# The last 16 rows of the contraction: their three products stacked in the partitions of one matmul

## The edit

The three 16-row products of chunk 19 become one matmul with 80 partitions. The host copies the 16 rows of `adj` and of the features three times into the fourth tile, at partitions 0, 32 and 64, with zeros between. ScalarE rounds all four tiles, VectorE makes the low part of the copy at partition 64 in place, and of the features at partition 0, in place too. The chunk then has 2 x 3 full matmuls and the stacked one: 7 instead of 9. The stacked matmul reads `a_hi`, so in this step `a_hi_used` is raised after the products with `a_lo`, and the stacked one comes last. The chunk's load grows from three tiles to four. For the second pass's features of chunk 19, GpSimd clears the fourth tile and ScalarE writes the three copies. The tensors `feat` are declared one by one instead of as one array.

```diff
-def rows_of(k):
+TAIL = (N - (NB - 1) * R) % P
+STACK = (0, 32, 64)
+STACKED = STACK[-1] + TAIL
...
-        self.rows = rows_of(k)
-        self.tiles = len(self.rows)
-        self.width = self.tiles * self.cols
+        self.tail = k == NB - 1
+        self.tiles = C // 2 if self.tail else C
+        self.width = C * self.cols
+        self.summed = (C - 1 if self.tail else C) * self.cols
...
-                sp.dma_start(raw[:, st.slot, 0:st.width], src[:, 0:st.width]).then_inc(raw_loaded[st.slot], 16)
+                sp.dma_start(raw[:, st.slot, 0:st.width], src).then_inc(raw_loaded[st.slot], 16)
...
+            pool.wait_ge(chunk_used, step_at(1, NB - 1, OLD_ITEM[NB - 1]).g + 1)
+            nc.gpsimd.memset(feat_f32[H2_LO[NB - 1]][:, C - 1], 0.0).then_inc(stack_cleared, 1)
...
                 if st.s >= SPLIT:
-                    act.wait_ge(a_hi_used, st.s - SPLIT + 1)
-                    act.wait_ge(a_lo_ready, st.s - SPLIT + 1)
+                    old = split_steps[st.s - SPLIT]
+                    act.wait_ge(a_hi_used, old.s + 1)
+                    act.wait_ge(a_lo_ready, old.s + 1)
+                    if old.tail:
+                        act.wait_ge(chunk_used, old.g + 1)
...
+                    if n == NB - 1:
+                        act.wait_ge(stack_cleared, 1)
+                        for low in STACK:
+                            last = nc.scalar.activation(
+                                h2_target(n)[low:low + TAIL, C - 1], h2_target(n)[0:TAIL, C - 2], ACT.Copy,
+                                scale=x1d[0:TAIL, C * F + C - 2:C * F + C - 1])
...
+                if c.k == NB - 1:
+                    tiles = slice(0, C // 2)
+                    nc.vector.tensor_tensor(feat[c.hi][0:TAIL, C - 1], feat_f32[c.lo][0:TAIL, C - 1],
+                                            feat[c.hi][0:TAIL, C - 1].bitcast(f32), ALU.subtract)
...
+                width, n = st.tiles * st.cols, st.cols
+                if st.tail:
+
+                    low = (slice(STACK[2], STACK[2] + TAIL), st.s % SPLIT, slice(3 * n, 4 * n))
+                    nc.vector.tensor_tensor(a_hi[low], raw[STACK[2]:STACK[2] + TAIL, st.slot, 3 * n:4 * n],
+                                            a_hi[low].bitcast(f32), ALU.subtract)
...
-                last.then_inc(a_hi_used, 1)
+                if not st.tail:
+                    last.then_inc(a_hi_used, 1)
                 pe.wait_ge(a_lo_ready, st.s + 1)
                 for out_, lo, hi, opens, closes in made:
-                    for t, rows in enumerate(st.rows):
-                        last = nc.tensor.matmul(out_, feat[0:rows, hi, t], low[0:rows, t * n:t * n + n],
-                                                start=False, stop=closes and t == st.tiles - 1)
+                    for t in range(st.tiles):
+                        last = nc.tensor.matmul(out_, feat[hi][:, t], low[:, t * n:t * n + n],
+                                                start=False, stop=closes and not st.tail and t == C - 1)
+                if st.tail:
+                    last.then_inc(a_hi_used, 1)
+                    for out_, lo, hi, opens, closes in made:
+                        last = nc.tensor.matmul(out_, feat[hi][0:STACKED, C - 1], high[0:STACKED, 3 * n:4 * n],
+                                                start=False, stop=closes)
                 last.then_inc(chunk_used, 1)
```

More of the change, by code:

```diff
@@ L308, in norms @@
                             act.wait_ge(chunk_used, step_at(1, NB - 1, OLD_ITEM[n]).g + 1)
-                        for c in range(C):
+                        for c in range(C if n < NB - 1 else C - 1):
                             last = nc.scalar.activation(h2_target(n)[:, c], x1d[:, c * F:(c + 1) * F], ACT.Relu,
@@ L427, in sum_chunk @@
                         dve.wait_ge(rows_summed, st.b)
-                    nc.vector.tensor_tensor(here, raw[:, first.slot, 0:st.width], raw[:, st.slot, 0:st.width],
+                    nc.vector.tensor_tensor(here, raw[:, first.slot, 0:st.summed], raw[:, st.slot, 0:st.summed],
                                             ALU.add).then_inc(summed, 2)
@@ L431, in sum_chunk @@
                 dve.wait_ge(summed, st.g)
-                nc.vector.tensor_tensor(here, here, raw[:, st.slot, 0:st.width], ALU.add).then_inc(summed, 1)
+                nc.vector.tensor_tensor(here, here, raw[:, st.slot, 0:st.summed], ALU.add).then_inc(summed, 1)
                 if st.pos == NB - 1:
@@ L572, in multiply @@
                     for out_, lo, hi, opens, closes in made:
-                        for t, rows in enumerate(st.rows):
-                            last = nc.tensor.matmul(out_, feat_f32[0:rows, lo, t], raw[0:rows, st.slot, t * n:t * n + n],
-                                                    start=opens and t == 0, stop=closes and t == st.tiles - 1)
+                        for t in range(C):
+                            last = nc.tensor.matmul(out_, feat_f32[lo][:, t], raw[:, st.slot, t * n:t * n + n],
+                                                    start=opens and t == 0, stop=closes and t == C - 1)
                     last.then_inc(chunk_used, 1)
@@ L654, with stacked @@
     from concourse.bass_utils import run_bass_kernel_spmd
+    def stacked(tiles):
+        for low in STACK:
+            tiles[NB - 1, low:low + TAIL, C - 1] = tiles[NB - 1, 0:TAIL, C - 2]
+        return tiles
     def rows(a):
@@ L659, in rows @@
         padded[:N] = np.asarray(a)
[L660 removed]
+        return stacked(np.ascontiguousarray(padded.reshape(NB, C, P, F).transpose(0, 2, 1, 3)))
     def columns(a):
@@ L673, in blocks @@
         out[:N] = a[lo:hi].T
-        return np.ascontiguousarray(out.reshape(NB, C, P, hi - lo).transpose(0, 2, 1, 3)).reshape(NB, P, -1)
+        return stacked(np.ascontiguousarray(out.reshape(NB, C, P, hi - lo).transpose(0, 2, 1, 3))).reshape(NB, P, -1)
     arrays = {
```

36 lines of the change are left out of this document (17 added, 19 removed).

## The program it belongs to

```
h = relu(layernorm(x));  x1 = x + relu(adj @ (item @ Wi.T + bi) + h @ Wu.T + bu)
h2 = relu(layernorm(x1));  d = rowsum(adj) ** -0.5
out = x1 + (d * (adj @ (d * h2))) @ W.T + b
```

## The kernel as it stood

| | us |
|---|---|
| median of three runs (lowest, highest) | 2368.87 (2363.96, 2370.43) |
| the profiled execution | 2365.57 |
| its span | 2363.7 |
| TensorE busy | 2340.8 (99%) |
| VectorE busy | 2110.3 (89%) |
| ScalarE busy | 1039.2 (44%) |

### Its profile

The page is one execution under the profiler, slowest core; times in us unless marked ns, Lnnn a source line. Parts: engine busy times, 40 slices in busy tenths (PEclk is TensorE's granted clock), DMA queues, the critical chain, the costliest instruction groups (busy, mean ns, idle before and its releaser), DMA issues.

```text
span 2363.7 us, 24607 instructions
## 1 busy us (share of the span) xinstructions
PE 2340.8 (99%) x9544; PEld 1703.7 (72%) x9544; DVE 2110.3 (89%) x1719; ACT 1039.2 (44%) x847; POOL 0.7 (0%) x7
## 2 busy tenths in 40 slices
PE   8999999999999999999999999999999999999999
PEld 4555566666777777777777777778788778888887
DVE  7999999999999989899899899898888888888887
ACT  2133232333343343333333333334766666666665
POOL 0000000000000000000000000000000000000000
PEclk9999999999999999999999999999999999999999
DMA  9878777776666666676676666667999999999997
GB/s 395 328 293 305 301 263 278 284 274 258 257 258 232 262 245 230 238 260 237 240 257 233 249 248 234 252 212 261 366 390 385 384 386 380 401 390 393 387 386 288
DMA packets 117764, 704.57 MB, mean 298 GB/s; under 512 B 13072, under 2 KB 14096, under 8 KB 42512
## 3 DMA queue, kind: packets, MB, share of 16 engines
q1 hardware_dynamic: 98496, 669.48, 74.2%
q10 hardware_dynamic: 19152, 33.53, 3.9%
HBM read 685.21 MB, written 17.74 MB: 297 GB/s over the span
## 4 chain that ended last, share of the span: by engine, by line
PE 93%; DVE 3%; DMA 2%; ACT 1%; issue 1%; SPq 0%; ACTq 0%; DVEq 0%
PE s_ps L574 22%; PE s_ps L590 17%; PE s_ps L582 17%; PE s_ps L584 17%; PE part_ps L584 5%; PE part_ps L582 5%; PE part_ps L590 5%; DMA raw<-adj 2%; DVE a_lo L413 1%; DVE acc L432 1%; DMA feat_f<-items 1%; PE nat L627 1%; ACT a_hi L275 1%; PE nat L609 1%; PE nat L607 1%
## 5 line engine op out<-in xcount | busy, mean ns | idle before, releaser
L275 ACT ACTIVATE a_hi<-raw 128x2048 fp32r<-128x2048 f32 (+2 forms) x491 | 902.7, 1842 | 849.9 <-PE part_ps L584 263.2
L413 DVE TENSOR_TENSOR a_lo<-raw,a_hi 128x2048 fp32r<-128x2048 f32 (+2 forms) x491 | 1077.2, 2198 | 211.5 <-ACT a_hi L275 209.3
L432 DVE TENSOR_TENSOR acc<-acc,raw 128x2048 f32<-128x2048 f32 (+1 forms) x360 | 795.1, 2209 | 11.4 <-DVE acc L432 0.5
L582 PE MATMUL s_ps<-a_hi,feat 128*128 128x512 f32 (+2 forms) x1924 | 791.4, 413 | 2.0 <-ACT a_hi L275 2.0
L584 PE MATMUL s_ps<-a_hi,feat 128*128 128x512 f32 (+2 forms) x1924 | 737.8, 385 | 0.0
L574 PE MATMUL s_ps<-raw,feat_f 128*128 128x512 f32 (+1 forms) x1312 | 576.6, 587 | 6.3 <-DMA raw<-adj 6.3
L590 PE MATMUL s_ps<-a_lo,feat 128*128 128x512 f32 (+2 forms) x1924 | 521.7, 390 | 10.3 <-DVE a_lo L413 9.7
L582 PEld LDWEIGHTS s_ps<-a_hi,feat 128*128 128x128 f32 (+1 forms) x1924 | 361.3, 188 | 112.3 <-issue 44.7
L574 PEld LDWEIGHTS s_ps<-raw,feat_f 128*128 128x128 f32 x1312 | 248.1, 190 | 263.6 <-issue 253.9
L590 PEld LDWEIGHTS s_ps<-a_lo,feat 128*128 128x128 f32 (+1 forms) x1924 | 351.8, 188 | 112.2 <-issue 25.4
L584 PEld LDWEIGHTS s_ps<-a_hi,feat 128*128 128x128 f32 (+1 forms) x1924 | 361.7, 188 | 87.3 <-issue 23.4
(11 more groups left out here) (56 smaller groups left out, 580.4 us busy)
## 6 DMA issues: line engine op xcount, KB each, us to landing
raw<-adj SPq DMA_DIRECT2D x587, 1024.0 KB, 6.8
raw<-adj SPq DMA_DIRECT2D x38, 768.0 KB, 6.0
raw<-adj_last SPq DMA_DIRECT2D x28, 544.0 KB, 4.0
x_and_d<-x1d ACTq DMA_DIRECT2D x20, 258.0 KB, 5.0
x_in<-x_and_d ACTq DMA_DIRECT2D x20, 258.0 KB, 8.0
feat_f<-items SPq DMA_DIRECT2D x20, 256.0 KB, 9.6
x_in<-xs ACTq DMA_DIRECT2D x20, 256.0 KB, 2.9
out<-res ACTq DMA_DIRECT2D x20, 256.0 KB, 6.1
```

Source lines behind the costliest of these rows:

```text
L275: nc.scalar.activation(a_hi[:, st.s % SPLIT, 0:st.width], raw[:, st.slot, 0:st.width], ACT.Copy).then_inc(a_hi_ready, 1)
L413: nc.vector.tensor_tensor(a_lo[:, st.s % SPLIT, 0:st.width], raw[:, st.slot, 0:st.width], a_hi[:, st.s % SPLIT, 0:st.width].bitcast(f32), ...
L432: nc.vector.tensor_tensor(here, here, raw[:, st.slot, 0:st.width], ALU.add).then_inc(summed, 1)
L582: nc.tensor.matmul(out_, feat[0:rows, lo, t], high[0:rows, t * n:t * n + n], start=opens and t == 0, stop=False)
```

## Forecast, written ahead of the run

TensorE was taken to bound the kernel, with the DMA queue just behind it in the second pass. First pass 23.6 us plus second pass 0 gave 2368.9 - 23.6 = 2345 us; range for 8 in 10: 2326 to 2361.

## On the chip

The kernel now needs 1.1% less time.

The changed kernel takes 2340.95 us, median of 4 runs (2332.73 to 2347.48), against 2368.84 before (there, too, of four runs now, where the table above has three): a ratio of 0.9885, 95% interval 0.9861 to 0.991. The forecast was 2345. The four runs of it lie 15 us apart, which is more than half of the gain, and the profiled execution is the slowest of them, 2347.48.

A forecast was written before the change was run, and what follows sets the result against it.

The forecast's parts named there:

- The price of a tail: TensorE at chunk 19: matmuls and shape changes take 2.85 us, after the change 1.59, saving 1.26 us for each tail.
- The rival in which it is still a change of shape: The 80-partition matmul still costs shape changes: 0.87 us saved a tail, 16 us in the first pass, about 2352; chance 0.12.
- The split of the 1.26 us: Of each tail's saving, 0.45 us is the two matmuls and 0.81 the changes between 128-row and 16-row work.
- What is added: Each tail: ScalarE rounding 0.43 us more, VectorE 1.91 us against 1.755, load 0.262 MB larger, 0.62 us of DMA time.
- The first pass: Blocks 1 to 18 save 1.26 us each, 22.7; block 0 saves 0.3 and block 19 0.6: 23.6 us.
- the rival in which it paces blocks 1 to 9: VectorE sets the pace in first-pass blocks 1 to 9; only blocks 10 to 18 gain, 11.3 us, about 2357; chance 0.08.
- The second pass: The pass stays as long as it was: 0 us taken, between -1 and +7.5, despite 11.8 us of new DMA time.
- the transfers can't follow: Second pass: TensorE could save 24 us, but transfers would have to end 24 us earlier with 11.8 us more to move.
- The expected sign: Second pass: ScalarE's waits for landing loads up from 19 to most steps, those for TensorE down from 204.
- the first rival: The second pass follows TensorE, so all tails count: 48 us saved, 2321; chance 0.12, halfway cases 0.08 more.
- ScalarE gets no new delay: At the tail, `a_hi` is released at nearly the same time as before, by 1.59 us against 1.65; no delay added.
- the late `part`: Second pass: full queue makes `part` late, VectorE waits 2 us in nine blocks from 11 on; 2375, slower; chance 0.06.

The follow-up runs named there:

- nine full matmuls: Kernel before, with chunk 19's third tile multiplied on all 128 partitions, zeros below the 16 rows, no stacking: 2345.1 us, ratio 0.99.
- `part` early: Changed kernel with the load of `part` issued at position 3 of a second-pass block instead of 8: 2327.3 us, ratio 0.9825.
- only the bytes: Kernel before, with the fourth tile of chunk 19 loaded too but not used: 2372.42 us, ratio 1.0007.
- the stack in the third tile: Changed kernel with `part` loaded at position 3 and the stack in the third tile, so three tiles loaded: 2327.99 us, ratio 0.9815.

## Afterwards

### Why the prediction was right, and where it was wrong

**The price of a tail: right.** The timeline of the changed kernel, TensorE, end of block 9's tail and the start of block 10, against the earlier trace rows:

```profile
2053.76 0.39 PE L614 MATMUL s_ps<-a_lo,feat 128*128 128x512 f32 x1
2053.99 0.40 PE L619 MATMUL s_ps<-a_hi,feat 80*128 80x512 f32 x1
2054.22 0.40 PE L605 MATMUL s_ps<-a_hi,feat 128*128 128x512 f32 x1
...
2056.27 1.20 PE L614 MATMUL s_ps<-a_lo,feat 128*128 128x512 f32 x4
2057.31 0.39 PE L605 MATMUL s_ps<-a_hi,feat 128*128 128x512 f32 x1
```

The matmul of 80 partitions has 0.23 us on either side, like a full one. The rival in which it is still a change of shape is out. The split of the 1.26 us, too, is measured: 14.7 us of the first pass go with the nine full matmuls and 7.8 with the two that stacking saves. Read with the Trainium skill, "TensorEngine Tiling (Array Packing)", section "Key Properties", by which changing the tiling mode drains the engine: the trace fits it, as the gaps of 0.31 us and more of the earlier trace rows are gone both with 80 and with 128 partitions. No row shows the mode itself.

**What is added: right.** Groups by shape of the changed kernel, beside the earlier trace rows:

```profile
L434 DVE TENSOR_TENSOR a_hi<-raw,a_hi 16x512 fp32r<-16x512 f32 x38 | 26.0, 683 | 9.7 <-ACT a_hi L281 9.1
...
L436 DVE TENSOR_TENSOR a_lo<-raw,a_hi 128x1024 fp32r<-128x1024 f32 x38 | 46.6, 1226 | 0.5
L619 PE MATMUL s_ps<-a_hi,feat 80*128 80x512 f32 x38 | 15.0, 395 | 0.0
```

683 + 1226 = 1.91 us, as worked out; the small instruction on 16 partitions costs what one on 128 does.

**The first pass: right.** 22.5 us by its seams, blocks 1 to 19, against 22.7 + 0.6; block 14, from the start of its weight products to the next block's, went from 89.27 to 88.01 us, 1.26. Block 0, taken at 0.3 faster, ends 0.7 later, so that from the start of the execution the pass is 21.8 us shorter (1641.6 to 1619.8), where 23.6 was forecast. VectorE followed TensorE, and the rival in which it paces blocks 1 to 9 is out.

**The second pass: three errors that cancelled.** The forecast took 0 by "the transfers can't follow". With `part` early it was 15.2 us faster, and the changed kernel in its profiled execution 5.2 slower.

*The first error* was to take a DMA share of 0.98 to 0.99 for a limit. In the run with only the bytes the blocks in which `part` was on time took 28.27 us as before, and with both the bytes and the shorter blocks the rate went to 403 and 404 GB/s at a share of 1.00 to 1.01. The share rose by 2% and the rate by more than 4%, so at 0.98 the transfers under way were slower than they had to be. With the stack in the third tile, 18 x 0.262 MB less move in the same time, and the share hardly shows it: 396 GB/s at 1.00 (blocks 1 to 18), against 404 at 1.01 for the whole of the same stretch with four tiles.

```profile
1685.90:2303.40 617.50, 615.89 (x2755) 503.20 (x2754) 543.40 (x351) 423.39 (x226) 0.00 (x0) 1.00 1.00 396
```

What made the transfers slower in the kernel before wasn't tested. The lead of chunk 19 in block 18, 4.3 us in the earlier trace rows, was 1.4 us in the kernel with `part` early (issued 2288.2, landed 8.6 us later, taken at 2298.22), and ScalarE took it without a wait for the landing. The expected sign, waits for landings in most steps, didn't come: 24 in the changed kernel, 20 with `part` early. The doubt against the first rival, that the mean would have to rise to 410, was answered nearly in full by the traces. One small reading is off: 435 leaves 2.6% above the clean window's 424, not 2.

*The second error* was the first rival's own price, 1.26 us for every tail there too. TensorE gained 0.82 a block (28.27 to 27.45). The term that was mis-sized is "ScalarE gets no new delay": the release of `a_hi` was as early as worked out, but the tail itself is over sooner, so that the chunk behind it overtakes its `a_lo`. In the timeline above that chunk takes 2057.31 - 2054.22 = 3.09 us instead of 2.72, which is 0.37 of the missing 0.44. That this wait is the loss is shown by its place and by its moving with the tail; that a third buffer would remove it wasn't tried with five slots.

*The third* was to give the late `part` a chance of 0.06 and to look for it in all nine later blocks. It came in four, and each cost not the 2 us taken there but 5.3 (21.3 over four): about 2.8 for the wait and 2.5 for the clock, which was at its lower level for 3.4 or 6.8 us (the estimate above). The clock stood in no term of the prediction. In the medians the late `part` costs 13.7 us in the changed kernel. The DMA issues of the second pass (count, KB each, median us to landing) of the kernel before, the changed one and the one with `part` early:

```profile
part<-part_of_second ACTq DMA_DIRECT2D x18, 256.0 KB, 10.4
```

```profile
part<-part_of_second ACTq DMA_DIRECT2D x18, 256.0 KB, 13.1
```

```profile
part<-part_of_second ACTq DMA_DIRECT2D x18, 256.0 KB, 7.6
```

In medians the second pass gave about 27.9 - 22.5 - 0.8 = 4.6 us, where the forecast had 0. By its parts: 15.2 from the tails (two profiled executions with next to no wait for `part`), 5.5 that the late `part` had cost the kernel before, less 13.7 that it costs the changed one: 7.0, 2.4 more than was measured, which is within the spread of these runs. With four runs 15 us apart the 4.6 itself is uncertain by some us. The total of 2341 against 2345 was met, as to the second pass, by this cancellation, which is luck, and not by the reasoning. Without the late `part` on either side the sum closes well: 22.5 + 0.2 (lead-in and seam) + 15.2 = 37.9, and 2364.06 - 2327.3 = 36.8 in medians of different chips.

**What stays open**: why `part` is late in some blocks and executions and not in others at the same order of the work, why the clock falls after some waits and not after others of the same length, and what a third `a_hi` buffer would bring.

### What to carry to other kernels

Before a remainder of few rows is stacked or restructured, multiply the whole zero-filled tile: here that alone, one line, was 1.0% of the 1.2%, because the three 16-row matmuls of a tail cost 0.81 us more in the changes of shape than full ones in their place. A busy share of the DMA engines near 1 is not a limit until a stretch at a higher rate is ruled out; look instead for which small load is taken at the head of an in-order engine's queue, and issue that one earlier, with more time than its slowest landing. When a step gets shorter, check that the chain which prepares the step behind it is as short, and judge a kernel by the spread of its runs too: 15 us of spread pointed to the wait that cost 13.7.

### What the runs showed of the hardware that was not expected

- One core held 403 and 404 GB/s over 401 and 217 us of mixed loads and stores, at a share of 1.00 and 1.01; 387 and 386 at 0.99 and 0.98 had looked full. The Trainium skill, "DMA: Bandwidth & Descriptors", section "Where 436 GB/s comes from", has the memory side bind at about 358 GB/s for one core, half of what it gives for the two cores of a stack; this measurement, of a kernel on one core, differs from it, and stays below the 435 that the page gives for the fabric.
- A single wait of TensorE of 3.29 us was followed by 3.4 us at 1.2 GHz (granted clock 0.51); with another, of 2.86 us, went 6.8 us (0.50): the late `part` cost 5.3 us a block on average (21.3 / 4). The length of a wait didn't decide it: after 2.05 us at the seam of the passes the clock fell in the changed kernel, after 2.06 at the same place it stayed full before, and with nine full matmuls it stayed full after waits of 2.53 and 2.60 us.
- 80 partitions cost a matmul what 128 do (0.23 us from start to start), and 16 partitions cost VectorE what 128 do (683 ns for 512 columns against 687).
